# Relative attention: four score banks in the last turn, and the first two score rounds moved between the rough calls of the beginning

**Profile.** How to read it: one execution, slowest core, us unless ns; L and a number is a source line. 1 busy time by engine, 2 the same in 40 slices (tenths; PEclk the granted TensorE clock), 3 DMA queues, 4 the chain that set the end, 5 groups by cost and what they waited for, 6 DMA issues and landing times. The chain is left out here.

```text
span 425.4 us, 5724 instructions; the slowest of 8 cores (419.4 to 425.4 us)
## 1 busy us (share of the span) xinstructions
PE 362.0 (85%) x2022; PEld 167.6 (39%) x2022; DVE 260.3 (61%) x481; ACT 221.0 (52%) x477; POOL 151.7 (36%) x153
## 2 busy tenths in 40 slices
PE   2987798999999987999886859959969878969885
PEld 1653232343333223344322416623446623446731
DVE  0389786886484425678861799546667337667422
ACT  2461133464646754789752563323686253776144
POOL 4028344463100000087792271114744004754100
PEclk9999999999999999999998955688979999978888
DMA  7636980000000004940000000000120000120000
GB/s 178 158 102 138 302 253 2 1 2 0 2 0 2 1 2 130 294 175 0 0 2 2 0 0 0 2 0 0 34 55 4 0 2 0 25 63 3 2 0 25
DMA packets 8125, 20.81 MB, mean 49 GB/s; under 512 B 1392, under 2 KB 4976, under 8 KB 7316
## 3 DMA queue, kind: packets, MB, share of 16 engines
q1 hardware_dynamic: 8096, 20.44, 17.0%
HBM read 16.37 MB, written 2.88 MB: 45 GB/s over the span
## 5 line engine op out<-in xcount | busy, mean ns | idle before, releaser
L749 ACT ACTIVATE probs<-psum 128x512 f32<-128x512 f32 x64 | 37.7, 596 | 42.7 <-PE psum L576 36.8
L839 DVE TENSOR_REDUCE max_wide<-psum 128x1 f32<-128x512 f32 x64 | 40.9, 684 | 14.9 <-PE psum L559 14.6
L970 POOL TENSOR_TENSOR hidden_parts<-hidden_gated,hidden_parts 128x512 f16<-128x512 f32 x32 | 38.7, 1235 | 23.9 <-ACT hidden_parts L1039 23.8
L1974 ACT ACTIVATE l_probs<-psum,l_negmax,l_rq 128x128 f32<-128x128 f32 x64 | 28.4, 457 | 12.6 <-DVE l_negmax L2049 6.6
L467 POOL TENSOR_TENSOR rot<-turned_halves 128x512 f32<-128x512 f32 x16 | 20.4, 1298 | 36.0 <-DVE turned_halves L831 36.0
L1117 DVE TENSOR_TENSOR hidden_gated<-hidden,psum 128x512 f32<-128x512 f32 x32 | 21.7, 683 | 11.7 <-PE psum L989 6.8
L1707 POOL TENSOR_TENSOR l_probs<-l_probs,l_prob_inverse 128x256 f32<-128x256 f32 x32 | 19.2, 614 | 22.0 <-DVE l_prob_inverse L2054 22.0
L574 PE MATMUL psum<-rot_hi,angle_hi 128*128 128x512 f16 x64 | 24.6, 385 | 0.8 <-ACT probs L749 0.7
L473 POOL TENSOR_TENSOR rot_lo<-rot,rot_hi 128x512 f16<-128x512 f32 x16 | 18.3, 1158 | 19.4 <-ACT rot_hi L742 19.4
L1039 ACT ACTIVATE hidden_parts<-hidden_gated 128x512 f16<-128x512 f32 x32 | 20.0, 630 | 9.2 <-DVE hidden_gated L1117 9.1
L575 PE MATMUL psum<-rot_lo,angle_hi 128*128 128x512 f16 x64 | 24.3, 379 | 0.0
(11 more groups left out here) (331 smaller groups left out, 868.7 us busy)
## 6 DMA issues: line engine op xcount, KB each, us to landing
l_weights<-in_l_weights SPq DMA_DIRECT2D x2, 2075.5 KB, 18.2
keys<-in_keys SPq DMA_DIRECT2D x1, 2048.0 KB, 12.3
values<-in_values SPq DMA_DIRECT2D x1, 2048.0 KB, 18.1
values<-values SPq DMA_DIRECT2D x14, 128.0 KB, 2.3
l_consts<-in_l_consts SPq DMA_DIRECT2D x1, 1104.0 KB, 9.1
ss_weights<-in_ss_weights SPq DMA_DIRECT2D x1, 812.0 KB
q_slots<-values SPq DMA_DIRECT2D x6, 128.0 KB, 2.3
k_slots<-values SPq DMA_DIRECT2D x6, 128.0 KB, 2.3
```

The lines of the kernel that those rows point to most:

```text
L749: nc.scalar.activation(probs[(4 * t + j) % 3][:, 2 * pair + rr], score_ps[rr], ACT.Exp, scale=SCALE).then_inc(exped, 1)
L839: nc.vector.tensor_reduce(max_wide[:, k, pair, rr, 8:9], rough_banks(u, k)[rr], AX_X, ALU.max).then_inc(maxed, 1)
L970: nc.gpsimd.tensor_tensor(hg_parts[x % (BEHIND + 1)][:, 1], hg[x % BEHIND][:], hg_parts[x % (BEHIND + 1)][:, 0], ALU.subtract).then_inc(lo ...
L1974: last = nc.scalar.activation(probs[u % 2][:, slot], score[u % 2][n][:, P * e:P * e + P], ACT.Exp, bias=negmax[u % 2][:, slot:slot + 1], s ...
```

**Timings so far.**

| what | value |
|---|---|
| time, median of 3 runs | 424.92 us (424.39 to 427.07) |
| the profiled execution's own time | 427.16 us |
| its span on the slowest core | 425.4 us |
| PE busy | 362.0 us (85%) |
| DVE busy | 260.3 us (61%) |
| ACT busy | 221.0 us (52%) |
| POOL busy | 151.7 us (36%) |
| granted TensorE clock of the slowest core, mean | 0.925 |

**Computes.**

```python
q = (x @ wq).reshape(Bs, Ss, H, HD)     # 16 heads of 8; k and v likewise
p = (pe @ wp).reshape(2 * Ss - 1, H, HD)
ac = jnp.einsum('bihd,bjhd->bhij', q, k)
bd_full = jnp.einsum('bihd,phd->bhip', q, p)
bd = bd_full[:, :, jnp.arange(Ss)[:, None], rel]
att = jax.nn.softmax((ac + bd) * scale, axis=-1)
attn_out = jnp.einsum('bhij,bjhd->bihd', att, v).reshape(Bs, Ss, Ds) @ wo
src = src + attn_out
```

**Change tried.** The last turn's score rounds alternate between the two score banks and the two rough banks. In the beginning, the second and fourth rough call of turn 0's second head pair are each followed by a score round of turn 0; the second of these rough calls writes the banks of `turn`, and the two turns of turn 1 that stood there come later. Rounds 0 and 1 of the main loop lose their score rounds, and ScalarE's and VectorE's orders follow.

```diff
-        def rough_banks(u, k):
-            return score_ps if u == 0 and k % 2 else rough_ps
+        def rough_banks(u, pair, k):
+            if (u, pair) == (0, 0) and k % 2:
+                return score_ps
+            return (a_ps, b_ps) if (u, pair, k) == (0, 1, 1) else rough_ps
+
+        def score_banks(t, j, pair):
+
+            return rough_ps if t == TURNS - 1 and SCORE_STEPS.index((j, pair)) % 2 else score_ps
...
+                        if (u, s) == (1, 0):
+                            pe.wait_ge(maxed, n_rough(0, 1, 1, 1))
...
+                    if (u, pair, k) == (0, 1, 1):
+                        pe.wait_ge(halves, 4)
                     for rr in range(2):
-                        before = 2 if u else 4
+                        before = 2 if u or (pair, k) == (1, NT - 1) else 4
...
                 def wait_scores_free(t, j, pair, rr):
-                    if n_score(t, j, pair, rr) > 2:
-                        pe.wait_ge(exped, n_score(t, j, pair, rr) - 2)
+                    at, n = n_score(t, j, pair, rr), SCORE_STEPS.index((j, pair))
+                    if t < TURNS - 1 or n == 0:
+                        if at > 2:
+                            pe.wait_ge(exped, at - 2)
+                    elif n == 1:
+                        pe.wait_ge(maxed, n_rough(t, 1, NT - 1, rr))
+                    else:
+                        pe.wait_ge(exped, at - 4)
 
                 def scores_content(t, j, pair):
                     if t == 0:
-                        pe.wait_ge(maxed, n_rough(0, 1, NT - 1, 1))
+                        pe.wait_ge(maxed, n_rough(0, 0, NT - 1, 1))
...
                 for k in range(NT):
                     rough_position(0, 1, k)
                     rough_content(0, 1, k)
-                    if k == 0:
+                    if k == 1:
                         turn_maxima(0, 0)
-                    elif k < NT - 1:
-                        turn(1, k - 1)
-                    keep_warm(1, av_ps)
+                        keep_warm(1, av_ps)
+                    if k == 2:
+                        turn(1, 0)
+                    if k % 2:
+                        scores_content(0, *SCORE_STEPS[k // 2])
+                        scores_position(0, *SCORE_STEPS[k // 2])
+                keep_warm(1, av_ps)
+                turn(1, 1)
                 pe.wait_ge(wo_here, 16)
                 for t in range(TURNS):
                     for n, (j, pair) in enumerate(SCORE_STEPS):
                         if t + 1 < TURNS:
-                            if t == 0 and n < 2:
-                                scores_content(t, j, pair)
-                                scores_position(t, j, pair)
                             rough_position(t + 1, n // NT, n % NT)
...
                 narrow(0, 3)
+                for n in range(2):
+                    exps(0, *SCORE_STEPS[n])
                 narrow(1, 0)
                 narrow(1, 1)
...
-                        exps(t, j, pair)
+                        if t or n >= 2:
+                            exps(t, j, pair)
...
                 maxima(0, 1, 0)
+                maxima(0, 1, 1)
                 finish_q(0, 0)
-                maxima(0, 1, 1)
+                maxima(0, 1, 2)
                 turn(1, 0)
-                maxima(0, 1, 2)
-                turn(1, 1)
                 maxima(0, 1, 3)
                 spread_maxima(0, 1)
+                turn(1, 1)
```

More of the change, by code:

```diff
@@ L544, in rough_position @@
                         pe.wait_ge(rot_hi_ready, HG * u + 2 * pair + 2)
+                    if (u, pair, k) == (0, 1, 1):
+                        pe.wait_ge(halves, 4)
                     for rr in range(2):
-                        before = 2 if u else 4
+                        before = 2 if u or (pair, k) == (1, NT - 1) else 4
                         if n_rough(u, pair, k, rr) > before:
                             pe.wait_ge(maxed, n_rough(u, pair, k, rr) - before)
-                        nc.tensor.matmul(rough_banks(u, k)[rr], rot_hi[u % 3][:, 2 * pair + rr, q_tile], angle_hi[:], start=True, stop=False)
+                        nc.tensor.matmul(rough_banks(u, pair, k)[rr], rot_hi[u % 3][:, 2 * pair + rr, q_tile], angle_hi[:], start=True, stop=False)
                 def rough_content(u, pair, k):
@@ L558, in rough_content @@
                     for rr in range(2):
-                        nc.tensor.matmul(rough_banks(u, k)[rr], qs[u][rows_of(rr), pair, q_tile], ks[u][rows_of(rr), pair],
+                        nc.tensor.matmul(rough_banks(u, pair, k)[rr], qs[u][rows_of(rr), pair, q_tile], ks[u][rows_of(rr), pair],
                                          start=False, stop=True).then_inc(rough, 1)
@@ L572, in by_position @@
                 def by_position(t, j, pair, rr, start):
-                    keys, r, ps = slice(P * j, P * j + P), 2 * pair + rr, score_ps[rr]
+                    keys, r, ps = slice(P * j, P * j + P), 2 * pair + rr, score_banks(t, j, pair)[rr]
                     nc.tensor.matmul(ps, angle_hi[:, keys], rot_hi[t % 3][:, r], start=start, stop=False)
@@ L578, in by_content @@
                 def by_content(t, j, pair, rr, start):
-                    return nc.tensor.matmul(score_ps[rr], ks[t][rows_of(rr), pair, P * j:P * j + P], qs[t][rows_of(rr), pair],
+                    return nc.tensor.matmul(score_banks(t, j, pair)[rr], ks[t][rows_of(rr), pair, P * j:P * j + P], qs[t][rows_of(rr), pair],
                                             start=start, stop=not start)
                 def wait_scores_free(t, j, pair, rr):
-                    if n_score(t, j, pair, rr) > 2:
-                        pe.wait_ge(exped, n_score(t, j, pair, rr) - 2)
+                    at, n = n_score(t, j, pair, rr), SCORE_STEPS.index((j, pair))
[6 more added lines that the diff above has]
+                        pe.wait_ge(exped, at - 4)
                 def scores_content(t, j, pair):
                     if t == 0:
-                        pe.wait_ge(maxed, n_rough(0, 1, NT - 1, 1))
+                        pe.wait_ge(maxed, n_rough(0, 0, NT - 1, 1))
                     pe.wait_ge(q_final, 2 * t + pair + 1)
@@ L748, in exps @@
                         act.wait_ge(scored, n_score(t, j, pair, rr))
-                        nc.scalar.activation(probs[(4 * t + j) % 3][:, 2 * pair + rr], score_ps[rr], ACT.Exp, scale=SCALE).then_inc(exped, 1)
+                        nc.scalar.activation(probs[(4 * t + j) % 3][:, 2 * pair + rr], score_banks(t, j, pair)[rr], ACT.Exp, scale=SCALE).then_inc(exped, 1)
                 def copy_av(t):
@@ L838, in maxima @@
                         dve.wait_ge(rough, n_rough(u, pair, k, rr))
-                        nc.vector.tensor_reduce(max_wide[:, k, pair, rr, 8:9], rough_banks(u, k)[rr], AX_X, ALU.max).then_inc(maxed, 1)
+                        nc.vector.tensor_reduce(max_wide[:, k, pair, rr, 8:9], rough_banks(u, pair, k)[rr], AX_X, ALU.max).then_inc(maxed, 1)
                 def spread_maxima(u, pair):
```

**Effect.** Run time went up by 1.1%.

The changed kernel takes 430.18 us (median of 5 runs) beside 426.38 us for the kernel before on the same chip: ratio 1.0109, 95% interval 1.0067 to 1.0151, so about 4.6 us slower; the medians differ by 3.8 us. Runs in which one die took longer at a lower granted clock are left out of every ratio, here the one of 430.18 us among them (429.67, 429.74 and 432.92 us remain), and where only two others remain, both are given.

The account below looks back on a forecast made before the run. In the beginning, VectorE's turn of the second half was taken to bound the kernel. Beginning +3.9, half pace +0.6 and banks -1.0 gave +3.5 us, 428.4 us, range 424.0 to 432.0.

Parts of the forecast that it names:

- the mechanism of the loss: Beginning: both score rounds stand ahead of the turn, VectorE idles some 2.7 us, and its product for (1, 1) slips.
- the size of the beginning: Beginning: VectorE's product for (1, 1) reaches 53.1 against 49.16, 3.9 us later.
- the three cases: Whole kernel: faster by over 1% 0.07, within 1% 0.54, slower by over 1% 0.39.
- a chain of undisturbed durations: Beginning: VectorE's maxima from 40.80, then subtraction, score rounds, rough calls and turn, up to its product at 53.1.
- Score rounds taken out of rounds 0 and 1 return almost nothing: Main loop: rounds 0 and 1 still go at VectorE's pace, so losing their score rounds gains almost nothing.
- The idle TensorE and its clock: Before the next turn: TensorE idles about 4 us, then its first matmuls run at half pace, costing 0.6 us.
- Four banks in the last turn: Last turn: removes TensorE's 0.72 us wait for the exponentials and a few tenths near the end, gaining 1.0 us.

**Why the prediction was right, and which terms were off.**

The forecast was 428.4 us, 3.5 more than before, in a range of 424.0 to 432.0. The kernel takes 430.18 us, ratio 1.0109 (1.0067 to 1.0151), about 4.6 us more. Direction, range and the mechanism of the loss held; the size of the beginning, and what the banks are worth in the time, did not. The ratio lies just past the likeliest of the three cases, within 1%, and its interval holds both.

**The main cause: VectorE's product for turn (1, 1), the second half of turn 1's first head pair, comes 4.53 us later, mostly because both score rounds were put ahead of work that VectorE waits for.** GpSimd, ScalarE and the first rough call of turn 1 follow this product. Counted from the first rough call of turn 0, it starts at 15.40 us before and 19.93 after (means of the cores). TensorE does its matmuls in program order; a score round of 1.8 us ahead of the third rough call of the second head pair left VectorE idle for 3.56 us on the slowest core, and one ahead of the turn held the turn up as well. With the same work in another order the loss went in two steps: score round 0 behind the third rough call brought the product to 17.37 us, the turn ahead of score round 1 as well to 16.00 us, and the attention then took 129.48 us, against 133.43 changed and 129.37 before. On cores at full clock (others ran a part of this stretch at half pace, the 1.2 GHz level, which blurs the means) the product starts at 14.60 us before and 19.26 changed, so 3.26 of 4.66 us are the places of the score rounds. The 1.40 left are, by the trace and not by a run of their own, mainly 1.2 us of maxima that VectorE now does ahead of the product. The Trainium skill states the rule in "PSUM — Partial Sum Buffer", section "Engine vs sequencer instructions": matmuls start and complete in program order. The trace agrees: the third rough call began at 46.71 us, behind the score round, although its banks had been read by 44.2 at the latest, the end of the four maxima that began at 41.71.

**The size of that term was too small.** The prediction said 3.9 us, read from one core's timeline. That core had part of the beginning at half pace, as these lines of the kernel before show (1.06 us for two matmuls that take 0.59 later, and VectorE idle for 1.51):

```profile
42.70 1.06 PE L549 MATMUL psum<-angle_hi,rot_hi 128*128 128x512 f16 x2
...
44.28 1.29 DVE L839 TENSOR_REDUCE max_wide<-psum 128x1 f32<-128x512 f32 x2 [1.51 <-PE psum L559]
...
44.93 0.59 PE L549 MATMUL psum<-angle_hi,rot_hi 128*128 128x512 f16 x2
```

The product started 16.09 us behind the first rough call, 1.49 later than the 14.60 of cores at full clock. Against it the prediction set a chain of undisturbed durations, 11.0 us from the maxima at 40.80 to the product; full-clock cores of the changed kernel took 10.27 for it, so the chain was 0.75 too long. The two errors partly cancelled, which is luck: the term came out at 3.9 where full-clock cores differ by 4.66 and the means by 4.53.

**Score rounds taken out of rounds 0 and 1 return almost nothing: held.** From the product to the second subtraction, where round 0 and the start of round 1 stand, the stretch did not shrink: 7.99 us before and 8.47 after, and 8.03 with the half pace taken out by warming products. Its length is that of the chain through GpSimd, ScalarE and VectorE, and TensorE's score rounds lay in its shadow. In the next stretch 0.22 us came back on seven cores; the eighth lost 1.36 at half pace, so the mean gain is 0.03.

**The idle TensorE and its clock: 0.6 us forecast, 0.48 measured in that stretch.** After an idle of 4.65 us the granted clock was 0.50 to 0.66 between 55 and 65 us on the slowest core, and matmuls of 512 columns started 0.43 us apart, which is the 1.2 GHz level, instead of 0.22. With seven warming products in the gap the stretch took 8.03 us on all cores and the kernel 429.52 us: this half pace is a small part of the loss. The forecast left out what came behind it on the slowest core, the 1.36 us above. "TensorE: Matmul & The Clock Gate" of the Trainium skill, section "Wait — 56ns, not 53.3ns?", gives 426.7 and 215.7 ns from start to start for these 512 columns at its two levels; the trace agrees with both, by 0.43 and 0.22 us.

**Four banks in the last turn: 1.0 us forecast, 0.93 measured, but not in the time.** The last turn went from 22.49 to 21.56 us on every core, since TensorE's wait of 0.72 us for the exponentials is gone. With the banks alone the kernel took 425.26 us, ratio 1.0001 (0.998 to 1.0021): that step counted a gain inside a stage as a gain of the slowest core. Nothing shows the rest growing by it: from the end of the attention on, the two traced runs with the banks alone took 260.96 and 259.95 us on the mean of the cores, and the kernel before 261.08. But single cores of these three range from 257.3 to 263.5 us there, and the slowest decides.

The terms add up: +4.53 + 0.48 - 0.02 (the three stretches between) - 0.93 = +4.06 us of attention. Without any half pace it would be 3.5 us: one core with the warming products stayed at full clock and took 132.11 us, three cores before 128.57 to 128.58. With the new beginning alone and two banks in the last turn, the two runs compared took 431.84 and 433.94 us.

**What to carry to other kernels.**

Filler work belongs behind the instruction that feeds the engine on the critical path, not ahead of it: here, on cores at full clock, the same two score rounds delayed the critical product by 4.7 us in one order and 1.4 in another. Before work is moved out of a stage, see whether it lay in the shadow of another engine there; if it did, moving it returns nothing. Read a base duration from a core and a stretch at full clock, or compare several cores, and don't count on seeing a stage's gain of 0.2% in the time of the slowest of eight cores when their spans differ by more.

**What was not expected of the hardware.**

Once the clock had fallen, it stayed low on the slowest core for most of 10 us while TensorE worked at VectorE's pace: TensorE began again at 57.46 us, was busy for 4.46 of the 5 us from 60 to 65 at a granted clock of 0.50, and its matmuls came back to 0.22 us apart only at about 67 us, during the first score round of the main loop. On the other cores of the same run the granted clock of the stretch from 60 to 65 us was 0.80 to 1.00.

Behind the attention the cores differ by more than the change gives or takes. In the run with both orders mended they left it within 0.04 us of each other in length (129.47 to 129.51), yet their spans go from 418.9 to 424.1 us, and 258.0 to 263.1 us of that lie behind the attention.
